# Spectral convolution kernel on eight cores: the last pair of channels loaded in five pieces, and a different order of work behind them

**Trace summary.** How to read it: one execution, slowest core, us unless ns; L and a number is a source line. 1 busy time by engine, 2 the same in 40 slices (tenths; PEclk the granted TensorE clock), 3 DMA queues, 4 the chain that set the end, 5 groups by cost and what they waited for, 6 DMA issues and landing times.

```text
span 295.7 us, 3817 instructions; the slowest of 8 cores (287.1 to 295.7 us)
## 1 busy us (share of the span) xinstructions
PE 232.1 (79%) x1394; PEld 120.9 (41%) x1394; DVE 173.3 (59%) x274; ACT 88.0 (30%) x181; POOL 13.7 (5%) x40
## 2 busy tenths in 40 slices
PE   0539988889999789798888999999999999980000
PEld 0113434333544335654463455545545554550000
DVE  0324333434333364796734799999999999992000
ACT  1333756653576642102232211211121121110000
POOL 0000000000000000367000000000000000000000
PEclk9998999998999999899968999999999999997555
DMA  7999999999999999999997999999999999999993
GB/s 207 302 339 354 334 320 347 341 340 346 330 350 340 319 276 265 265 255 272 255 324 277 331 334 267 335 315 337 335 316 372 359 350 342 356 350 351 355 354 140
DMA packets 14273, 93.55 MB, mean 316 GB/s; under 512 B 2352, under 2 KB 2480, under 8 KB 3632
## 3 DMA queue, kind: packets, MB, share of 16 engines
q1 hardware_dynamic: 9360, 59.77, 65.1%
q10 hardware_dynamic: 4896, 33.56, 32.4%
HBM read 59.76 MB, written 33.55 MB: 316 GB/s over the span
## 4 chain that ended last, share of the span: by engine, by line
DMA 27%; DVE 20%; issue 17%; PE 15%; SPq 10%; ACT 1%; DVEq 0%
DMA xres<-in_x_dram 24%; DVE xres L1060 15%; SPq L436 9%; PE pa L484 4%; DMA xres<-n_L_conv_coeff_real_dram 3%; DVE gs L1052 2%; PE pa L552 1%; PE pb L536 1%; PE pb L614 1%; PE pb L653 1%; PE t L706 1%; PE m L672 1%; DVE const L1060 1%; PE pb L525 1%; PE pa L672 0%
## 5 line engine op out<-in xcount | busy, mean ns | idle before, releaser
L484 PE MATMUL pa<-xres,const 128*64 128x512 f32 x256 | 67.1, 641 | 23.8 <-DMA xres<-in_x_dram 23.8
L926 DVE SCALAR_TENSOR_TENSOR junk_d<-xres 128x1024 bf16<-128x1024 f32 x34 | 41.7, 1225 | 71.0 <-DMA xres<-in_x_dram 70.3
L775 ACT ACTIVATE gs<-pb 128x512 fp32r<-128x512 f32 x32 | 19.4, 607 | 83.6 <-PE m L707 30.9
L484 PEld LDWEIGHTS pa<-xres,const 128*64 128x64 f32 x256 | 17.7, 142 | 49.0 <-issue 48.5
L692 PE MATMUL pb<-spec,zall 112*32 112x512 f32 x256 | 35.7, 631 | 0.7 <-issue 0.7
L784 ACT ACTIVATE junk_a<-xres 128x1024 bf16<-128x1024 f32 x30 | 31.6, 1054 | 6.7 <-DMA xres<-in_x_dram 6.3
L1060 DVE TENSOR_TENSOR xres<-t,xres 128x512 f32<-128x512 f32 x42 | 27.0, 684 | 1.2 <-PE t L707 0.9
L1060 DVE TENSOR_TENSOR xres<-m,xres 128x512 f32<-128x512 f32 x42 | 27.0, 683 | 0.3
L1060 DVE TENSOR_TENSOR xres<-pa,xres 128x512 f32<-128x512 f32 x40 | 25.7, 684 | 0.3
L1052 DVE TENSOR_TENSOR gs<-pb,gs 64x512 fp32r<-64x512 f32 x32 | 22.2, 695 | 2.9 <-ACT gs L775 1.9
L989 DVE STREAM_TRANSPOSE xres<-xres 128x1024 f32<-128x1024 f32 x16 | 18.8, 1220 | 6.6 <-DMA xres<-n_L_conv_coeff_real_dram 3.5
(11 more groups left out here) (128 smaller groups left out, 191.7 us busy)
## 6 DMA issues: line engine op xcount, KB each, us to landing
xres<-in_x_dram SPq DMA_DIRECT2D x43, 1024.0 KB, 32.1
out_dram<-xres ACTq DMA_DIRECT2D x29, 1024.0 KB, 28.8
xres<-n_L_conv_coeff_real_dram SPq DMA_DIRECT2D x24, 128.0 KB, 16.6
xres<-n_L_conv_coeff_imag_dram SPq DMA_DIRECT2D x16, 128.0 KB, 17.5
xres<-n_L_conv_coeff_imag_dram SPq DMA_DIRECT2D x8, 256.0 KB, 6.7
out_dram<-xres ACTq DMA_DIRECT2D x4, 512.0 KB, 6.1
xres<-in_L_conv_w_real_dram SPq DMA_DIRECT2D x4, 288.0 KB, 8.0
xres<-in_L_conv_w_imag_dram SPq DMA_DIRECT2D x4, 288.0 KB, 9.3
```

The source lines that it names most:

```text
L484: return nc.tensor.matmul(fa[s % 2][64 * i:64 * i + 64, :], con("row_dft", 64 * j, 64), xres[:, at:at + W], start=(j == 0), stop=(j == NJ ...
L775: return nc.scalar.activation(dst, src, ACT.Copy, scale=scale)
L926: nc.vector.scalar_tensor_tensor(junk_d[:, :].bitcast(BF16), xs, 1.0, xs, ALU.mult, ALU.mult, accum_out=sq[:, col:col + 1]).then_inc(s_sqd, 1)
```

**Timings so far.**

| what | value |
|---|---|
| time, median of 3 runs | 302.4 us (301.42 to 302.86) |
| span of the profiled execution, slowest core | 295.7 us (core 6; the cores: 287.1 to 295.7) |
| TensorE matmul busy | 232.1 us, 79% |
| VectorE busy | 173.3 us, 59% |
| ScalarE busy | 88.0 us, 30% |
| GpSimd busy | 13.7 us, 5% |
| moved by DMA | 93.55 MB, mean 316 GB/s |

**Computes.**

```python
def _L0_conv_ref(x, coeff_real, coeff_imag, proj):
    Wc = einsum('or,rijc->oijc', proj, coeff_real) + 1j * einsum('or,rijc->oijc', proj, coeff_imag)
    x_ft = rfftn(x, axes=(-2, -1))
    out_ft = zeros(...)
    out_ft[:, :, :32, :32] = einsum('bcij,oijc->boij', x_ft[:, :, :32, :32], Wc)
    return irfftn(out_ft, s=(512, 512))

def _L1_conv_ref(x, w1_real, w1_imag, w2_real, w2_imag):
    x_ft = rfft2(x)
    lo = einsum('bixy,ioxy->boxy', x_ft[:, :, :12, :12], w1)
    hi = einsum('bixy,ioxy->boxy', x_ft[:, :, -12:, :12], w2)
    out_ft[:, :, :12, :12] = lo
    out_ft[:, :, -12:, :12] = hi
    return irfft2(out_ft)

def _gn(v, G=16, eps=1e-5):      # groups of two channels
    g = v.reshape(B, G, C // G, H, W)
    m, s = g.mean((2, 3, 4)), g.var((2, 3, 4))
    return ((g - m) / sqrt(s + eps)).reshape(v.shape)

x = x + _L0_conv_ref(_gn(x), ...)
x = x + _L1_conv_ref(_gn(x), ...)
```

**Change tried.** The last two channels (30 and 31) are loaded in five pieces under three semaphores: first the first halves of both, then the second half of channel 30 and the third quarter of channel 31, then the last quarter of channel 31. Row transform and squares follow these pieces, and the column transform of the pair before comes behind all of them. The middle group of the selection takes pairs 8 to 11 and is selected and copied during the first pass; the last group takes pairs 12 to 15 in place of pair 15 alone. The mean square is computed ahead of the last column transform, the mean between the two parts of the last selection. The multiplication that makes the scales `mrs` runs on GpSimd in place of VectorE.

```diff
-TAKES = [0, HALF, NP - 1, NP]
+TAKES = [0, HALF, NP - 4, NP]
+LATE = C - 2
...
 def transfers(c):
 
-    return 0 if c == C - 1 else 1
+    return 0 if c >= LATE else 1
...
-        def loaded(c, half=1):
-            if c == C - 1:
-                return s_last[half], 16
+        def loaded(c):
+            if c >= LATE:
+                return piece(c - LATE + 1)
             return s_x[c % NS], 16 * (c // NS + 1)
+
+        def piece(n):
+
+            return s_last[n], (32, 32, 16)[n]
...
-                if c < C - 1:
-                    sp.dma_start(xbuf(c % NS), xv[c]).then_inc(s_x[c % NS], 16)
-                else:
-                    for n, part in enumerate((slice(0, 3 * W), slice(3 * W, 4 * W))):
-                        sp.dma_start(xbuf(c % NS)[:, part], xv[c][:, part]).then_inc(s_last[n], 16)
+                sp.dma_start(xbuf(c % NS), xv[c]).then_inc(s_x[c % NS], 16)
+
+            def load_last_pair():
+                before = (C - 1 - NS) // 2 + 1
+                sp.wait_ge(s_fa, before)
+                sp.wait_ge(s_sqa, 2 * before)
+                sp.wait_ge(s_sqd, 2 * before)
+                for n, i, j0, j1 in ((0, 0, 0, 2), (0, 1, 0, 2), (1, 0, 2, 4), (1, 1, 2, 3), (2, 1, 3, 4)):
+                    c, part = LATE + i, slice(W * j0, W * j1)
+                    sp.dma_start(xbuf(c % NS)[:, part], xv[c][:, part]).then_inc(s_last[n], 16)
...
-            for c in range(2, C):
+            for c in range(2, LATE):
                 load_x(c)
+            load_last_pair()
...
                 if part == 0:
                     pe.wait_ge(s_rows, s - 1)
-                    pe.wait_ge(*loaded(2 * s))
-                    pe.wait_ge(*loaded(2 * s + 1, half=0))
-                    for j in range(NJ):
-                        for i in range(2 if j < NJ - 1 else 1):
-                            row_part(s, i, j)
-                else:
-                    pe.wait_ge(*loaded(2 * s + 1, half=1))
-                    row_part(s, 1, NJ - 1).then_inc(s_fa, 1)
+                pe.wait_ge(*piece(part))
+                for i, j in (((0, 0), (1, 0), (0, 1), (1, 1)), ((0, 2), (1, 2), (0, 3)), ((1, 3),))[part]:
+                    last = row_part(s, i, j)
+                if part == 2:
+                    last.then_inc(s_fa, 1)
...
-            def moments():
+            def mean_square():
                 pe.wait_ge(s_projs, 5)
+                pe.wait_ge(s_wide, 1)
+                nc.tensor.matmul(t0[:, EX2:EX2 + 1], sq_wide, con("share"), start=True, stop=True)
+
+            def mean():
                 pe.wait_ge(s_wide, 2)
-                nc.tensor.matmul(t0[:, EX2:EX2 + 1], sq_wide, con("share"), start=True, stop=True)
                 nc.tensor.matmul(t0[:, MEAN:MEAN + 1], dc_wide, con("mean"), start=True, stop=True)\
                     .then_inc(s_mom, 1)
...
                     turn_proj()
                 if s == HALF + 1:
                     take(0)
+                if s == TAKES[2]:
+                    take(1)
             turn_rows(NP - 2)
-            last_row_transform(NP - 1, 0)
+            for part in range(3):
+                last_row_transform(NP - 1, part)
             col_transform(NP - 2)
-            last_row_transform(NP - 1, 1)
-            take(1, (0,))
             turn_rows(NP - 1)
-            take(1, (1,))
+            mean_square()
             col_transform(NP - 1)
-            moments()
-            take(2)
+            take(2, (0,))
+            mean()
+            take(2, (1,))
...
                     projections()
                 if s == HALF + 1:
                     copy_spectra(0)
+                if s == TAKES[2] + 1:
+                    copy_spectra(1)
             s = NP - 1
             copy_cols(s - 1)
+            copy_last_rows(s)
             copy_halves(s - 1)
-            copy_last_rows(s)
             copy_last_cols(s)
             copy_halves(s)
-            copy_spectra(1)
             copy_spectra(2)
...
             def last_squares(s):
-                dve.wait_ge(*loaded(2 * s))
+                dve.wait_ge(*piece(0))
                 square(2 * s, 0, 2 * s)
-                square(2 * s, 1, 2 * s + 1)
-                dve.wait_ge(*loaded(2 * s + 1, half=0))
-                square(2 * s + 1, 0, 2 * s + 2)
-                dve.wait_ge(*loaded(2 * s + 1))
+                square(2 * s + 1, 0, 2 * s + 1)
+                dve.wait_ge(*piece(1))
+                square(2 * s, 1, 2 * s + 2)
+                dve.wait_ge(*piece(2))
                 square(2 * s + 1, 1, 2 * s + 3)
...
             def first_scaled():
 
-                dve.wait_ge(s_rs, 2)
-                nc.vector.tensor_scalar(mrs[:, :], con("block"), sv[:, 7:8], None, ALU.mult).then_inc(s_mrs, 1)
                 dve.wait_ge(s_mrs, 1)
                 dve.wait_ge(s_xt, 1)
                 dve.wait_ge(s_take, 3)
@@ -1080,6 +1092,8 @@
...
             pool.wait_ge(s_rs, 1)
             pool.wait_ge(s_var, 4)
             nc.gpsimd.tensor_tensor(sv[:, 7:8], sv[:, 5:6], expo[:, :], ALU.pow).then_inc(s_rs, 1)
+            pool.wait_ge(s_rs, 2)
+            nc.gpsimd.tensor_scalar(mrs[:, :], con("block"), sv[:, 7:8], None, ALU.mult).then_inc(s_mrs, 1)
             pool.wait_ge(s_take, 3)
             pool.wait_ge(s_wide, 2)
             pool.wait_ge(s_mrs, 1)
```

More of the change, by code:

```diff
@@ L315, in two_layers @@
         s_x = [sem(f"s_x{n}") for n in range(NSLOT)]
-        s_last = [sem(f"s_last{n}") for n in range(2)]
+        s_last = [sem(f"s_last{n}") for n in range(3)]
         s_out = [sem(f"s_out{n}") for n in range(NSLOT)]
```

**After the run.** New time over old: 1.0127, so slower.

| | before | after |
|---|---|---|
| time, median | 301.9 us (301.30 to 302.86, 4 runs) | 305.6 us (304.72 to 309.37, 4 runs) |
| ratio after / before | | 1.0127, 95% interval 1.0081 to 1.0173 |
| span of the profiled execution, slowest core | 295.7 us | 302.4 us (its run took 304.72 us) |
| spans of the eight cores | 287.1 to 295.7 us | 294.7 to 302.4 us |
| moved by DMA, mean rate | 93.55 MB, 316 GB/s | 93.55 MB, 309 GB/s |

The change made the kernel 3.65 us slower at the median, 1.3% by the ratio. The forecast was 0.5 us faster, with a range of 300.0 to 303.4 us. (The ratio leaves out one execution of the changed kernel, that of 309.37 us, in which one die was slowed.) The spans of the two profiled executions lie further apart, by 6.7 us, so the places in the two traces are compared and not the spans.

What follows compares the result with a forecast made beforehand. The prediction took the kernel to be bound by its transfers, where only gaps count: 302.4 us less 0.2 us (coefficients' gap) and 0.3 us (part of the gap at 155 to 160 us) gives 301.9 us, between 300.0 and 303.4 us.

Steps and rivals of the forecast that it cites:

- TensorE gains about 3.6 us behind the landing of the last pair: Last pair's row parts: some 2 us instead of 5.7 us from landing, so first products start about 3.6 us earlier.
- this gain would be lost in the stream of coefficients: Seventh and eighth coefficient units: products wait for queued transfers, so asking 3.6 us earlier brings them forward only 0.2 us.
- the transfers, and not TensorE, set the end: End of the kernel: the stores drain at a DMA share of 1.01 while every engine is idle.
- only gaps in the transfers count: DMA stream: gains only 0.2 us from the 126 to 128 us gap and a little of 1.2 us between 155 and 160.
- The term of the sum for the transfers: Coefficient stream at 126 to 128 us: transfer comes forward only by the gap, 0.11 * 2 = 0.2 us faster.
- The way to slower that it named: TensorE idles, clock stays at half speed before the stores, 155 to 160 us gap grows 2.5 us: 304.9 us; slower 0.16.

**Why the prediction was wrong.**

**The main cause.** Loading the last two channels in five pieces slows the transfers, and the transfers set the end: the last of the eight units of coefficients, which are loaded behind these channels, was ready 4.0 us later (transposed by 149.12 in place of 145.15 us, means of eight cores). With the pieces alone put into the kernel before, it took 1.0143 of its time (303.6 us beside 299.3 us); with the pieces undone and everything else of the change kept, 1.0011 (299.8 us). The whole change took 1.0127 (305.6 us beside 301.9 us).

**How the pieces slow them.** The first two pieces move only the first 4 KB of every 8 KB row. Their packets took 357 and 277 ns where full rate is about 190 ns for 4 KB (8 KB in 387 ns). With 8 packets per DMA engine and piece that is an estimate of 8 * 0.17 + 8 * 0.09 = 2.0 us. The two last quarters, in packets of 2 KB, took 132 and 219 ns where full rate is about 97 ns, 8 * 0.035 + 8 * 0.12 = 1.2 us; the one such quarter before the change took 156 ns, or 0.5 us. Seen by the rate it is the same: over 98 to 112 us the mean of the eight cores fell from 310 to 259 GB/s. 51 GB/s * 14 us is 0.71 MB, which at the 262 GB/s of the coefficients that follow (112 to 145 us of the kernel before) takes 2.7 us. Behind that stretch the DMA share stays at 1.00 or more (means of the eight cores, 112 to 145 us), so no gap adds to it. The rest of the 3.65 us is not accounted for.

Loading the same two channels in 4 KB packets with even and odd partitions on different halves took 301.1 us, and with both on the same half 304.2 us. The kernel before took 299.3 us beside them. So 3.1 of the 4.9 us that equal halves cost come from which halves move together, and not from the size of the packets. (Both kernels also delay the first product, to 126.8 and 129.1 us from 122.3, and their DMA share falls to 0.79 and 0.84 between 120 and 130 us; the 3.1 us take in what that does. The durations of the packets, 209 to 230 ns against 276 to 353 ns in three of four groups, do not depend on it.) The half changed at both ends, so the runs do not tell reads from writes. What resource the equal halves share is not seen in any run, and neither is what part the other cores have in it. The Trainium skill, "DMA: Bandwidth & Descriptors", section "Latency and other measured facts", gives copies of 128 partitions that fell from 207 GB/s at a row pitch of 512 KiB to 103 GB/s at 4 MiB, and came back to 214 GB/s when 4 KiB were added to the pitch; it infers, as not verified, that streams in step meet in the same memory channels. Here the pitch is 8 KB, and with every second row moved from its other half the mean of the eight cores between 98 and 112 us was 288 GB/s in place of 255. That is like it in kind; whether it is the same mechanism no run here shows.

**What the prediction had right.**
- That TensorE gains about 3.6 us behind the landing of the last pair. The slowest cores have 3.5 us: 10.0 in place of 13.5 us from the end of that wait to the first product with the coefficients.
- That this gain would be lost in the stream of coefficients. With the pieces undone the first product came 2.5 us sooner after the last square than before the change, the eighth unit was no sooner ready (145.9 against 145.2 us), and the time did not change (interval 0.9974 to 1.0047).
- That the transfers, and not TensorE, set the end. This is just what made the change slow.

**The step that failed.** The prediction held that the pieces leave the stream as it was: it said "only gaps in the transfers count" and looked for changes in the DMA share alone. The term of the sum for the transfers was 0.2 us faster. It should have been 3 to 4 us slower (2.7 us by the rate that was lost, 4.0 us by the eighth unit), as the rate can fall while the share stays at 0.9 and more: 350 GB/s at a share of 0.93 before, 223 at 0.95 after, between 102 and 104 us on the slowest cores. The prediction found that the kernel is bound by its transfers, and then priced the one part of the change that alters transfers only by when its pieces arrive.

**The way to slower that it named was another.** It feared that TensorE would idle ahead of the stream, that its clock would stay low before the stores begin, and that a gap in the transfers would grow. Between 155 and 160 us the granted clock did fall, from 0.91 to 0.74 as means of the eight cores (the slowest cores show the opposite, 0.74 and 1.00). But with the pieces undone it was 0.75 there, without a loss, and the DMA share did not fall after the change (mean 0.94 before, 1.00 after). So neither the clock nor a gap in that stretch explains the loss.

**What stays open.** In the profiled execution of the changed kernel channel 29, loaded as before, already landed 2.0 us late (104.2 against 102.2 us, means of eight cores). With the pieces alone it landed at 102.0 us. That kernel lost as much, but with a gap behind its late first product (DMA share 0.88 between 120 and 130 us). So it is open what made channel 29 late, and how much of the loss came with it. On the slowest core the 16 DMA engines landed their shares of the last piece between 109.2 and 116.7 us (median 113.2); why some are that late was not studied. Half-row packets are not slow in every place: the second half of channel 30 took 183 ns a packet in the changed kernel and with equal halves, the second half of channel 31 took 353 ns with equal halves. Why is open.

**What to carry to other kernels.**

Where a kernel is bound by its transfers, price a change by what it does to GB/s first, and by when engines can start second; a DMA share above 0.9 can hide a rate that has halved. Cutting a transfer into pieces along the row, so that all partitions move the same half of every row together, can cost more than the earlier start brings. Time saved on an engine ahead of a queue of transfers did not come out at the end here, where the queue had not run dry.

**What the runs showed of the hardware.**

Loads of 4 KB out of 8 KB rows took nearly their share of a whole row's time or up to twice that, by which half each partition moves at that moment: 209 to 230 ns a packet with the halves mixed over even and odd partitions, 276 to 353 ns in three of four groups with equal halves (183 ns in the other), where a whole row of 8 KB takes 387 ns. Packets of 6 KB out of the same rows, as in the kernel before, showed no such loss (266 ns); the 2 KB packets beside them took 156 ns, where a quarter of 387 is 97.
